# One vision-tower layer on one core: state space, norm attention and expert preparation as one program

## The chip, the cores and the metric

The kernel runs on one core of a Trainium2 chip. It computes two layers of a small vision tower for 8 images of 256 tokens with 512 features each (2048 tokens). A time is the device time of one execution in microseconds. The median of three runs of the kernel before is 1394.33 (1393.17 to 1401.54).

## The reference, cut to what matters

The change lies in the first layer. `h` has the shape 8 images (`c`) x 256 tokens x 512 positions (the feature axis).

```python
# state space: 64 complex terms for each token and image, x the complex coefficients
dt  = exp(log_dt);  w = -exp(log_w_real) + 1j * w_imag          # (256, 64)
K   = (w * dt)[:, :, None] * arange(512)
Cm  = x_complex * (exp(w * dt) - 1) / w                         # (8, 256, 64)
h   = 2 * real(einsum('chn,hnl->chl', Cm, exp(K)))              # (8, 256, 512)
# norm attention: norms and the sum run over the 256 tokens of an image
y   = layernorm(h);  q, k, v = split(y @ W + b, 3)              # W is 512 x 1536
h  += (q / norm(q, axis=1)) * sum(k / norm(k, axis=1) * v, axis=1)
# 8 experts of 352, top 2 by a softmax router, and a shared expert of 704
y   = layernorm(h)
h  += shared(y) + sum over the two chosen experts of score * expert(y)
```

Behind it come lightning attention and a feed-forward block with ternary weights. They are the same before and after, except that the root mean squares of the feed-forward weights (2 x 4 MB), which they use, are formed in the first layer.

## The kernel before, in words

Each stage is a program of its own for five engines and the transfer queues, with a barrier behind it. Inside a stage each engine's instructions stand in a written order, and semaphores tie the engines together. SP issues most loads and stores, ACT's queue the loads of the experts, POOL's queue the indirect transfers.

**`s4_stage`** (0 to 190.2). Tables: VectorE forms exponentials and coefficients for all 256 tokens in a chain of small instructions, ScalarE tanh, sines and exponentials (L287 ff). Sums: 16 steps of 16 tokens (called channels in the code). In a step VectorE multiplies four tables (L277 and the lines after) and adds two (L283), TensorE makes 32 small f32 products (L324; the trace counts 64 for each step), and ScalarE copies the result in four instructions (L312) into `hT`, features on the partitions and tokens along the columns. Two buffers alternate.

**`attn_stage`** (190.2 to 427.6). A load of 3 MB of weights, then four blocks of 512 tokens. `LayerNorm` (from L350) works on transposed data: POOL adds feature chunks in pairs, TensorE multiplies by a constant matrix for mean and variance, VectorE centres and scales, ScalarE squares and takes the root. q, k and v are f32 products of 512 columns in the loop over four feature chunks `fc` (L603). ScalarE copies (L622) and squares, VectorE sums k times v (L690), forms the coefficient and adds the update to `hT`. Beside this the second LayerNorm of the block before runs, split in fp16 high and low parts (POOL L453 makes the low one), ScalarE squares all weights of the experts (12 transfers of 1.5 MB) for one scale for each of the three weight kinds, and squares the feed-forward weights (8 transfers of 1 MB).

**`moe_stage`** (427.6 to 889). Preparation (to 482.6): norm scales, the last block's LayerNorm, transposes of all 16 token tiles on TensorE, stores of `h`, DMA transposes of the normed tokens into rows, six of the 66 weight pieces. A piece is 512 to 768 columns of f32 weights from DRAM: ScalarE scales it into an fp16 high part (L833), VectorE subtracts for the low part (L839). Then 18 slots (3 token blocks x 6 chunks of the shared expert): TensorE makes gate and up products (L100) and the down product of the slot before (L111), each as high x high, high x low, low x high; the other 60 pieces are converted beside them, four in each of the first 13 slots. VectorE's routing stands in three parts behind slots 1, 3 and 5: `shift`, `ranks`, `places`. POOL then writes the token list with 32 indirect transfers. Then 39 tiles of 128 routed tokens: an indirect gather, a DMA transpose, rise (L997), silu, a transpose of the hidden part, fall (L1010), a store.

After that follow `lightning_stage` (889 to 1265) and `ffn_stage`.

## Time and profile before

| | us |
|---|---|
| median of three runs | 1394.33 (1393.17 to 1401.54) |
| the profiled execution, its own time | 1403.15 |
| its span in the trace | 1401.4 |
| TensorE busy | 1086.8 (78%) |
| VectorE busy | 774.6 (55%) |
| ScalarE busy | 544.4 (39%) |
| POOL busy | 178.6 (13%) |
| mean granted TensorE clock | 0.905 |

All rows of the trace are in microseconds from the start of the span; DVE is VectorE, ACT ScalarE, POOL GpSimd, SP SyncE, PE TensorE, PEld its weight loads. L324 is line 324 of the kernel. Busy time of a matmul is modelled, and a busy engine isn't one at its peak. The granted clock is a share of 2.4 GHz, so 0.50 is 1.2 GHz.

### The profile page before, as it was taken

To read this page: it belongs to the slowest core of one execution; us is meant where nothing else is said; L and a number is where in the kernel's file an instruction comes from. 1 tells how busy PE (TensorE), PEld (TensorE's weight loads), DVE (VectorE), ACT (ScalarE), POOL (GpSimd) and SP (SyncE) were. 2 spreads that over 40 slices of the span, in tenths; PEclk is the share of its full clock that TensorE was granted. 3 is DMA by queue.
4 is the path that set the end of the run, shared out by engine and by line. 5 is a ranking of instruction groups with operands and counts; after the bars stand their busy time and mean duration, and the time that the engine had idled before them with its cause. 6 is when DMAs were issued, how large, how long until landed. Compare 5 with 4: busy or idle time off the path is not lost. (4 is left out here: it accounts for less than half of the span.)

```text
span 1401.4 us, 17325 instructions
## 1 busy us (share of the span) xinstructions
PE 1086.8 (78%) x6023; PEld 570.4 (41%) x6034; DVE 774.6 (55%) x1233; ACT 544.4 (39%) x980; POOL 178.6 (13%) x147
## 2 busy tenths in 40 slices
PE   0025539999983595779999999877998989984998
PEld 0025523444442242334455555433544535452443
DVE  7999932474543457553112212256776766377984
ACT  5524334667564342443232332252211120105763
POOL 0000031243222100720111111111101010000000
PEclk9986558999996698999999999988998999997999
DMA  2000050523436962564688778566424131112665
GB/s 72 0 0 0 0 210 0 205 110 120 171 144 148 251 170 85 139 177 125 154 174 183 180 175 183 188 228 195 91 62 104 46 76 31 31 31 62 133 132 109
DMA packets 196630, 164.54 MB, mean 117 GB/s; under 512 B 155920, under 2 KB 156432, under 8 KB 195024
## 3 DMA queue, kind: packets, MB, share of 16 engines
q1 hardware_dynamic: 178048, 118.49, 31.5%
q10 hardware_dynamic: 11808, 26.48, 6.8%
q0 software_dynamic: 6704, 18.64, 4.9%
q8 instruction: 44, 0.72, 0.2%
q14 instruction: 26, 0.21, 0.0%
HBM read 100.81 MB, written 25.99 MB: 90 GB/s over the span
## 5 line engine op out<-in xcount | busy, mean ns | idle before, releaser
L603 PE MATMUL at_ps<-xn,at_W 128*128 (+1 forms) x384 | 175.8, 617 | 7.9 <-DVE xn L444 7.9
L324 PE MATMUL s_ps<-s_G,s_E 128*64 128x64 f32 x1024 | 56.2, 304 | 130.6 <-DVE s_E L283 130.6
L997 PE MATMUL mo_ps<-mo_experts,mo_xT 128*128 x936 | 148.8, 316 | 3.1 <-DMA mo_xT<-mo_xg 3.1
L100 PE MATMUL mo_ps<-xn,shared_weights 128*128 128x512 f16 (+1 forms) x432 | 103.9, 396 | 48.1 <-DVE mo_hf L1215 32.9
L603 PEld LDWEIGHTS at_ps<-xn,at_W 128*128 128x128 f32 x384 | 75.9, 199 | 105.0 <-issue 105.0
L997 PEld LDWEIGHTS mo_ps<-mo_experts,mo_xT 128*128 128x128 f16 x936 | 92.4, 99 | 58.5 <-issue 3.8
L324 PEld LDWEIGHTS s_ps<-s_G,s_E 128*64 128x64 f32 x1024 | 53.4, 210 | 133.2 <-DVE s_E L283 133.2
L1232 DVE SCALAR_TENSOR_TENSOR mo_sir<-mo_ps,hidden_scale,mo_sir 128x352 f32<-128x352 f32 x39 | 22.8, 583 | 152.3 <-PE mo_ps L997 152.3
L1616 PE MATMUL li_ps<-li_px,li_W 128*128 128x512 f16 x384 | 87.5, 390 | 8.3 <-ACT li_qk L1420 8.3
L100 PEld LDWEIGHTS mo_ps<-xn,shared_weights 128*128 128x128 f16 (+1 forms) x432 | 43.4, 104 | 106.3 <-DVE mo_hf L1215 37.9
L1010 PE MATMUL mo_ps<-mo_experts,mo_hT 128*128 (+1 forms) x351 | 82.0, 379 | 0.8 <-DMA mo_hT<-mo_hdr 0.8
L839 DVE SCALAR_TENSOR_TENSOR mo_experts<-mo_raw,mo_ws,mo_experts 128x704 f16<-128x704 f32 (+1 forms) x48 | 46.7, 974 | 56.0 <-ACT mo_experts L833 55.1
L1885 PE MATMUL ff_pa<-ffn_rounded_weights,ff_xqT 128*128 128x512 bf16 x250 | 58.6, 386 | 23.3 <-DMA ff_xqT<-ff_xq 23.0
L1562 DVE TENSOR_TENSOR li_pt<-li_ps,li_mask 128x384 f32<-128x384 f32 x128 | 62.3, 549 | 21.8 <-PE li_ps L1639 21.4
L690 DVE CUSTOM_DVE_ANT_0 at_junk<-at_qkv 128x256 f32<-128x256 f32 x32 | 24.2, 794 | 85.2 <-ACT at_qkv L622 85.2
L312 ACT ACTIVATE hT<-s_ps 64x256 f32 x64 | 38.7, 605 | 70.7 <-PE s_ps L324 70.1
L938 POOL DMA_INDIRECT mo_xg<-x_rows,mo_lst x39 | 37.1, 951 | 225.7 <-DMA mo_xT<-mo_xg 172.3
L833 ACT ACTIVATE mo_experts<-mo_raw,mo_ws 128x704 f16<-128x704 f32 (+1 forms) x48 | 42.9, 896 | 58.0 <-DVE mo_experts L839 58.0
L1420 ACT ACTIVATE li_qk<-li_ps,li_bqk,li_product_scales 128x512 f32<-128x512 f32 x32 | 24.8, 775 | 99.0 <-PE li_ps L1616 99.0
L1616 PEld LDWEIGHTS li_ps<-li_px,li_W 128*128 128x128 f16 x384 | 38.2, 100 | 58.1 <-issue 15.9
L1894 PE MATMUL ff_po<-ffn_rounded_weights,ff_gqT 128*128 128x512 bf16 x251 | 59.0, 386 | 3.5 <-DMA ff_gqT<-ff_gq 3.1
L1360 POOL DMA_INDIRECT li_y<-tile_rows,places x32 | 30.5, 954 | 229.6 <-DVE h_tokens L1452 131.5
(302 smaller groups left out, 1890.4 us busy)
## 6 DMA issues: line engine op xcount, KB each, us to landing
at_moe_weights<-in_mo_wn SPq DMA_DIRECT2D x12, 1536.0 KB, 9.4
mo_raw<-in_mo_e ACTq DMA_DIRECT2D x32, 352.0 KB, 3.1
tile_rows<-mo_y SPq DMA_DIRECT2D x39, 256.0 KB, 2.6
at_ffn_weights<-in_ff_w SPq DMA_DIRECT2D x8, 1024.0 KB, 4.9
li_fw<-in_ff_w SPq DMA_DIRECT2D x32, 256.0 KB, 2.7
mo_raw<-in_mo_e ACTq DMA_DIRECT2D x16, 384.0 KB, 3.2
mo_raw<-in_mo_s ACTq DMA_DIRECT2D x16, 256.0 KB, 3.7
h_rows<-mo_ht ACTq DMA_DIRECT2D x16, 256.0 KB, 4.2
```

Of the source, the lines that this page charges most:

```text
L100: mm = nc.tensor.matmul(ps[0:rows, m], SW[:, a, f], x[:, b, kc], start=(kc + i == 0), stop=(kc == QD - 1 and i == 2))
L312: ins = a.activation(dst, ps[64 * ch:64 * ch + 64, w, :, :, :, odd], ACT.Copy)
L324: mm = nc.tensor.matmul(ps[half:half + 64, w, h // 2], Et[:, w, h, :], Gx[:, w, h], start=(n == 0), stop=(n == 1), skip_group_check=True)
L603: mm = nc.tensor.matmul(ps[:, p, m], W[:, kc, m * D + fc * P:m * D + fc * P + P], xn[:, bass.ds(t, 1), kc].squeeze(1), start=(kc == 0), st ...
L833: act.activation(hi, stage[:, j % 3, 0:size], ACT.Copy, scale=ws[:, m:m + 1]).then_inc(s_hi, 1)
L839: nc.vector.scalar_tensor_tensor(out=lo, in0=stage[:, j % 3, 0:size], scalar=ws[:, m:m + 1], in1=hi, op0=ALU.mult, op1=ALU.subtract).then_ ...
L997: mm = t_.matmul(bank, xT[i % 3][:, a, kc], AR[:, bass.ds(e, 1), b, f].squeeze(1), start=(kc + n == 0), stop=(kc == QD - 1 and n == 2))
L1010: mm = t_.matmul(ps[:, 2 + i % 2], hT_r[r, i % 3, 3 * a + c], AR[r, bass.ds(e, 1), b, f].squeeze(1), start=(c + n == 0), stop=(c == 2 and ...
L1562: v.tensor_tensor(pt[:, g % 2, j], sc[:, j, 0:SC], mask[:, fc, j], ALU.mult).then_inc(s_mk[j], 1)
L1616: mm = nc.tensor.matmul(dst, W[:, m, a, kc, fc * P:fc * P + P], x[:, b, kc], start=(kc + n == 0), stop=(kc == QD - 1 and n == 2))
L1885: mm = nc.tensor.matmul(pa[:, c], xqT[:, w, q], w1[:, q, c * 512:c * 512 + 512], start=(q == 0), stop=(q == QD - 1))
L1894: mm = nc.tensor.matmul(po[:, w], gqT[:, w, q], w2[:, q], start=(q == 0), stop=(q == FK - 1))
```

## The change

The three stages become one program, `front_stage`, without barriers inside. `hT` is replaced by `hS` (positions on the partitions, 64 of an image half at a time). `LayerNorm`, `router_products` and the three stages are deleted.

**At the start**, the 3 MB of q, k, v weights and the router's are loaded, ScalarE squares them (three squares, then a root) ahead of tanh and sine, and POOL splits them into fp16 high and low parts (nine instructions of 2048 columns) while VectorE makes the tables.

**The loop** runs over 8 pairs of steps (256 tokens each; a pair holds 32 tokens of all 8 images). A pair is turned by 16 TensorE transposes into PSUM with tokens on the partitions, VectorE takes mean and variance there and normalises, ScalarE and VectorE make high and low parts, two DMA transposes bring features back to the partitions, and q, k, v are made for the pair before the last one: 144 fp16 products of 256 columns (three for each f32 one) for a pair. TensorE's written order in an iteration: first step, half of q, k, v, second step, the other half, the turn. ScalarE copies q, k, v (twelve instructions) and squares q and k; POOL multiplies k and v and adds the three sums (ten instructions of 512 columns a pair). ScalarE also squares the expert weights in 42 pieces of 512 KB. Two more iterations carry q, k, v alone.

**Update in rows.** Norms and sums of all pairs give one coefficient matrix. For each image TensorE multiplies q (transposed, 128 columns) by a diagonal matrix and adds `hS` by products with the identity: two tiles of 128 tokens in rows. For each of the 16 tiles ScalarE copies, VectorE takes statistics and normalises, SP stores `h`, transposes the normed tile by DMA and stores it. Experts 4 and 5 (12 pieces) are converted ahead of this, the 18 pieces of the shared expert beside it.

**Slots.** 36 pieces are left, two a slot (none in one, three in the last two). The low part of a piece is made by VectorE or by POOL, which also scales its own pieces; ScalarE makes the high part. The logits stand in slots 0 and 2 and in the update, the routing is cut into ten parts behind slots 3 to 12, the top two come from maxima instead of all pairs of scores, and the token list comes from 32 small products with one-hot matrices, not from indirect transfers.

**Tile loop.** As before, with 32 loads of 256 KB of the feed-forward weights on ACT's queue and a ScalarE square of each; the few instructions for the two roots stand behind it.

```diff
-def s4_stage(nc, hT, prm, xri, cst, sem):
-class LayerNorm:
-def router_products(nc, ps, x, Wr):
-def attn_stage(nc, hT, xn, ones, eps, w_d, b_d, wn_d, wmax, fw_d, fsum, wr_d, lg, ln2_sems, sem):
-def moe_stage(nc, hT, xn, ones, eps, ln2_sems, wmax, fsum, finv, frs, wr_d, lg, keep, dram, e_d, s_d, id_d, tri_d, triu_d, tile_d, tok_d):
...
+def front_stage(nc, hS, parts, ones, eps, finv, frs, lg, keep, dram, prm, xri, cst, w_d, b_d, wr_d, wn_d, fw_d, e_d, s_d, id_d, tri_d, triu_d, iota_d, tok_d):
...
+            who = "vector" if len(pieces) % 5 in (1, 3) else "pool"
...
         @block.sync
...
+            for i in range(NPAIR):
+                for half in range(2):
+                    sp.wait_ge(s_xl, 2 * i + half + 1)
...
+                    sp.dma_start_transpose(xT[:, i % 2].rearrange("p s q f -> p (s q) f")[:, :, half * P:half * P + P], xr[:, half]).then_inc(s_xt[half], 16)
...
+            for n in range(NT + 1):
+                if n < NT:
+                    sp.wait_ge(s_he, n + 1)
+                    sp.dma_start(h_rows[n], ht[:, n % 4]).then_inc(s_hs[n % 4], 16)
+                if n:
+                    j = n - 1
+                    sp.wait_ge(s_xq, j + 1)
+                    sp.dma_start_transpose(parts[:, j // TT].rearrange("p s q f -> p (s q) f")[:, :, j % TT * P:j % TT * P + P], rows[:, j % 4]).then_inc(s_pt[j % 4], 16)
+                    sp.dma_start(x_rows[j], rows[:, j % 4]).then_inc(s_xs[j % 4], 16)
...
+        @block.gpsimd
...
+            for m in range(3):
+                raw, hi, low = (x.rearrange("p q f -> p (q f)") for x in (raww[:, m], W[:, m, 0], W[:, m, 1]))
+                g.tensor_scalar(raw, raw, wsa[:, m:m + 1], None, ALU.mult).then_inc(s_wp, 1)
+                pool.wait_ge(s_wp, 3 * m + 1)
+                g.tensor_copy(hi, raw).then_inc(s_wp, 1)
+                pool.wait_ge(s_wp, 3 * m + 2)
+                g.tensor_tensor(low, raw, hi, ALU.subtract).then_inc(s_wp, 1)
+            for i in range(NPAIR):
+                for half in range(2):
+                    f = slice(2 * half, 2 * half + 2)
+                    pool.wait_ge(s_sq[half], i + 1)
+                    if i == 0:
+                        g.tensor_tensor(acc3[:, 2, f], kq[:, half], vq[:, half], ALU.mult).then_inc(s_ac[half], 1)
+                        continue
+                    pool.wait_ge(s_ac[half], i)
+                    g.tensor_tensor(vq[:, half], kq[:, half], vq[:, half], ALU.mult).then_inc(s_kv[half], 1)
+                    g.tensor_tensor(acc3[:, 0, f], acc3[:, 0, f], q2[:, half], ALU.add)
+                    g.tensor_tensor(acc3[:, 1, f], acc3[:, 1, f], k2[:, half], ALU.add)
+                    pool.wait_ge(s_kv[half], i)
+                    g.tensor_tensor(acc3[:, 2, f], acc3[:, 2, f], vq[:, half], ALU.add).then_inc(s_ac[half], 1)
...
+                g.tensor_tensor(diag[:, c % 2], ident[:].unsqueeze(1).to_broadcast([P, QD, P]), coef[:, :, c].unsqueeze(2).to_broadcast([P, QD, P]), ALU.mult).then_inc(s_dg, 1)
...
+        @block.tensor
...
+            def step(s):
+                w = s % 2
+                pe.wait_ge(s_E, s + 1)
+                if s >= 2:
+                    pe.wait_ge(s_h, s - 1)
+                for g in range(GH):
+                    half = 64 * (g % 2)
+                    for n, Gx in enumerate((G1, G2)):
+                        mm = t_.matmul(hp[half:half + 64, w, g // 2], Et[:, w, g, :], Gx[:, w, g], start=(n == 0), stop=(n == 1), skip_group_check=True)
+                mm.then_inc(s_mm[w], 1)
+            def turn(i):
+                pe.wait_ge(s_h, 2 * i + 2)
+                pe.wait_ge(s_xf, 2 * i)
...
+                cols = slice(i * P, i * P + P)
+                for a in range(8):
+                    for half in range(2):
+                        r = slice(64 * half, 64 * half + 64)
+                        mm = t_.transpose(tr[:, half, a * 64:a * 64 + 64], hS[r, a].rearrange("p h c -> p (h c)")[:, cols], ident[r, r])
+                mm.then_inc(s_tr, 1)
+            def qkv(i, fc):
+                p = fc % 2
+                if fc == 0:
+                    pe.wait_ge(s_wp, 9)
+                    for half in range(2):
+                        pe.wait_ge(s_xt[half], 16 * i + 16)
+                pe.wait_ge(s_ev[p], 2 * i + fc // 2)
+                x = xT[:, i % 2]
+                for m in range(3):
+                    dst = ps[:, 4 + 2 * p + m // 2, m % 2 * TW:m % 2 * TW + TW]
+                    for kc in range(QD):
+                        for n, (a, b) in enumerate(((0, 0), (0, 1), (1, 0))):
+                            mm = t_.matmul(dst, W[:, m, a, kc, fc * P:fc * P + P], x[:, b, kc], start=(kc + n == 0), stop=(kc == QD - 1 and n == 2), skip_group_check=True)
+                mm.then_inc(s_mq[p], 1)
+            for i in range(NPAIR + 2):
+                n = i - 2
+                if i < NPAIR:
+                    step(2 * i)
...
+                if n >= 0:
+                    qkv(n, 0)
+                    qkv(n, 1)
...
+                if i < NPAIR:
+                    step(2 * i + 1)
+                if n >= 0:
+                    qkv(n, 2)
+                    qkv(n, 3)
+                if i < NPAIR:
+                    turn(i)
...
+            def update(c):
...
+                for fc in range(QD):
+                    q = qs[:, fc].rearrange("p n (h r c) -> p (n h) r c", r=2, c=B)
+                    for half in range(2):
+                        t_.matmul(up_bank(2 * c + half)[:, fc * P:fc * P + P], q[:, :, half, c], diag[:, c % 2, fc], start=True, stop=False, skip_group_check=True)
+                    for a in (2 * fc, 2 * fc + 1):
+                        for half in range(2):
+                            r = slice(64 * half, 64 * half + 64)
+                            mm = t_.matmul(up_bank(2 * c + half)[:, a * 64:a * 64 + 64], hS[r, a, :, c], ident[r, r], start=False, stop=True, skip_group_check=True)
...
         @block.scalar
...
+            for m in range(3):
+                act.wait_ge(s_wld[m], 16)
...
+                a.activation(junk, raww[:, m], ACT.Square, accum_out=wn[:, m:m + 1]).then_inc(s_wc, 1)
...
+            a.activation(wn[:], ps[:, 2, 0:4], ACT.Sqrt, scale=float(D)).then_inc(s_wc, 1)
             act.wait_ge(s_dve, N_FR)
...
+            def take_h(s):
+                w = s % 2
+                act.wait_ge(s_mm[w], s // 2 + 1)
+                a.activation(hS[:, :, 8 * s:8 * s + 8], hp[:, w].rearrange("p h c a -> p a h c"), ACT.Copy).then_inc(s_h, 1)
+            def take_qkv(i, fc):
+                p, half = fc % 2, fc // 2
+                act.wait_ge(s_mq[p], 2 * i + half + 1)
+                if p == 0 and i:
+                    act.wait_ge(s_ac[half], i)
+                for m, dst in enumerate((qs[:, fc, i], kq[:, half, p], vq[:, half, p])):
+                    src = ps[:, 4 + 2 * p + m // 2, m % 2 * TW:m % 2 * TW + TW].rearrange("p (r h c) -> p h r c", r=2, c=B)
+                    ins = a.activation(dst.rearrange("p (h r c) -> p h r c", r=2, c=B), src, ACT.Identity, scale=dq[:, m:m + 1], bias=bqk[:, m, fc:fc + 1])
+                ins.then_inc(s_ev[p], 1)
...
+            for n in range(NT + 1):
+                if n < NT:
+                    take_up(n)
+                if n:
+                    tile_high(n - 1)
...
+                for j in shared_pieces(n):
+                    high(j)
+                if n < NT:
+                    tile_std(n)
...
+                q = i - 2
+                if 0 <= q < 32:
+                    act.wait_ge(s_fl, 16 * q + 16)
+                    a.activation(fw[:], fw[:], ACT.Square, accum_out=fsq[:, q:q + 1]).then_inc(s_fq, 1)
+                    if q + 1 < 32:
+                        act.wait_ge(s_fq, q + 1)
+                        act.dma_start(fw[:], fw_d[:, (q + 1) * D:(q + 2) * D]).then_inc(s_fl, 16)
...
         @block.vector
...
+            for i in range(NPAIR + 1):
+                if i < NPAIR:
+                    step(2 * i)
...
+                if i:
+                    pair_means(i - 1)
+                    pair_norm(i - 1)
+                if i < NPAIR:
+                    step(2 * i + 1)
+                if i:
+                    pair_low(i - 1)
...
+            for n in range(NT + 1):
+                if n < NT:
+                    tile_means(n)
+                if n:
+                    tile_low(n - 1)
+                if n < NT:
+                    tile_norm(n)
+                for j in shared_pieces(n):
+                    if pieces[j][8] == "vector":
+                        low(j)
...
+                if s == 3:
                     shift()
+                if s == 4:
+                    first()
...
+                if s == 12:
+                    hot(1)
+                for j in slot_pieces(s):
+                    if pieces[j][8] == "vector":
+                        low(j)
```

## Rows read from the trace of the kernel before

**Rows 1.** Busy time by stage: window, us; busy us (count) PE, PEld, DVE, ACT, POOL; clock; DMA share; GB/s.
```profile
0.00:83.10 83.10, 0.00 (x0) 0.00 (x0) 73.11 (x72) 41.01 (x61) 0.20 (x4) 1.00 0.09 30
83.10:190.20 107.10, 56.24 (x1024) 53.44 (x1024) 93.68 (x80) 38.70 (x64) 0.00 (x0) 0.66 0.00 0
...
213.50:427.60 214.10, 197.34 (x504) 91.78 (x504) 100.74 (x176) 141.03 (x388) 52.20 (x25) 0.95 0.31 123
427.60:482.60 55.00, 22.67 (x97) 14.26 (x97) 20.46 (x27) 18.56 (x29) 12.11 (x6) 0.66 0.87 219
482.60:670.30 187.70, 149.49 (x660) 65.95 (x660) 99.34 (x158) 78.33 (x106) 39.44 (x36) 0.92 0.53 143
670.30:889.00 218.70, 215.64 (x1275) 125.37 (x1275) 43.37 (x79) 65.38 (x119) 33.16 (x35) 0.98 0.76 170
```

**Rows 2.** Timeline, tables: start, us, engine, line, operation, out<-in [idle before <-releaser].
```profile
18.07 1.28 ACT L291 ACT_TABLE_LOAD   x1
...
20.29 0.29 DVE L232 TENSOR_SCALAR s_t<-s_th 128x256 f32<-128x256 f32 x1 [2.69 <-ACT s_chf L292]
...
83.10 1.22 DVE L277 TENSOR_TENSOR s_E<-s_tab 128x1024 f32 x1 [0.45 <-DVE s_tab L227]
...
199.09 1.91 ACT L414 ACTIVATE at_ln<-at_ln 128x2048 f32<-128x2048 f32 x1 [9.71 <-DVE at_ln L409]
```

**Rows 3.** Transfers: name, queue, kind, count, KB each, median us from issue to landing.
```profile
at_W<-in_at_w SPq DMA_DIRECT2D x1, 3072.0 KB, 10.1
...
mo_xT<-mo_xg SPq DMA_TRANSPOSE x39, 4.3
```

**Rows 4.** Timeline, POOL beside VectorE.
```profile
299.22 0.41 DVE L690 CUSTOM_DVE_ANT_0 at_junk<-at_qkv 128x256 f32<-128x256 f32 x1
...
299.52 4.07 POOL L453 TENSOR_TENSOR xn<-at_ln,xn 128x2048 f32 x1 [10.90 <-DVE xn L448]
...
299.56 4.30 DVE L690 CUSTOM_DVE_ANT_0 at_junk<-at_qkv 128x256 f32<-128x256 f32 x1
...
306.14 1.26 POOL L395 TENSOR_TENSOR at_ln<-at_ln 128x512 f32<-128x512 f32 x1
...
445.64 1.59 POOL L422 TENSOR_TENSOR mo_ln<-mo_ln 128x512 f32<-128x512 f32 x1
```

**Rows 5.** Timeline, the sums: VectorE's first instruction of two steps.
```profile
95.78 1.22 DVE L277 TENSOR_TENSOR s_E<-s_tab 128x1024 f32 x1 [0.63 <-DVE s_E L283]
...
101.94 1.23 DVE L277 TENSOR_TENSOR s_E<-s_tab 128x1024 f32 x1 [0.27 <-DVE s_E L283]
```

**Rows 6.** Groups by line: names, count | busy us, mean ns | idle before, releaser.
```profile
L997 PE MATMUL mo_ps<-mo_experts,mo_xT 128*128 x936 | 148.8, 316 | 3.1 <-DMA mo_xT<-mo_xg 3.1
...
L324 PE MATMUL s_ps<-s_G,s_E 128*64 128x64 f32 x1024 | 56.2, 304 | 130.6 <-DVE s_E L283 130.6
...
L312 ACT ACTIVATE hT<-s_ps 64x256 f32 x64 | 38.7, 605 | 70.7 <-PE s_ps L324 70.1
...
L1773 DVE TENSOR_REDUCE ff_mx<-ff_gf 128x1 f32<-128x2048 f32 x16 | 36.6, 2286 | 6.1 <-ACT ff_gf L1855 6.1
...
L1639 PE MATMUL li_ps<-li_qk 32*128 32x128 f32 x256 | 32.4, 294 | 0.0
```

**Rows 7.** Windows: preparation while TensorE has only transposes, columns as in the first group.
```profile
454.00:460.00 6.00, 3.94 (x16) 2.72 (x16) 0.00 (x0) 2.00 (x5) 0.00 (x0) 0.50 1.13 289
```

**Rows 8.** Timeline, TensorE in shared slots.
```profile
533.65 2.77 PE L100 MATMUL mo_ps<-xn,shared_weights 128*64 128x512 f16 x6 [10.42 <-DVE mo_hf L1215]
...
563.89 2.74 PE L100 MATMUL mo_ps<-xn,shared_weights 128*128 128x512 f16 x6 [12.15 <-DVE mo_hf L1215]
...
649.22 2.75 PE L111 MATMUL mo_ps<-shared_weights,mo_hd 128*128 128x512 f16 x12
...
656.99 2.75 PE L111 MATMUL mo_ps<-shared_weights,mo_hd 128*128 128x512 f16 x12
```

**Rows 9.** Windows: 40 us of the tile loop, columns as in the first group.
```profile
720.00:760.00 40.00, 40.00 (x240) 23.26 (x239) 8.35 (x15) 11.58 (x22) 7.58 (x8) 1.00 0.83 185
```

More of the change, by code:

```diff
@@ L835, in low, with up_bank @@
-        def low(dve, j):
-            src, hi, lo, m, size, e = pieces[j]
-            dve.wait_ge(s_hi, j + 1)
-            nc.vector.scalar_tensor_tensor(out=lo, in0=stage[:, j % 3, 0:size], scalar=ws[:, m:m + 1], in1=hi, op0=ALU.mult, op1=ALU.subtract).then_inc(s_w, 1)
-        def slots():
-            for t in range(3):
-                for c in range(6):
-                    yield 6 * t + c, t, c
-        def copy_block(act, t):
-            act.wait_ge(s_dn, 6 * t + 6)
-            act.wait_ge(s_rt[t % 2], 128 * (t // 2) + 128)
-            for i in range(4):
-                ins = nc.scalar.activation(sums[t][:, i], acc[:, i], ACT.Copy, scale=kdn[:, 0:1])
-            ins.then_inc(s_sev, 1)
+        def up_bank(n):
+            c, half = n // 2, n % 2
+            return ps[:, 2 + 2 * (c % 2) + half]
@@ L916, in _ @@
             sp.wait_ge(s_ys[1], 16 * 19)
+            for b in range(4):
+                sp.wait_ge(s_hs[b], 16 * 4)
         @block.gpsimd
@@ new lines, in squares, with load @@
+            def squares(i, half):
+                for p in range(2):
+                    act.wait_ge(s_ev[p], 2 * i + half + 1)
+                f = slice(2 * half, 2 * half + 2)
+                a.activation(acc3[:, 0, f] if i == 0 else q2[:, half], qs[:, f, i], ACT.Square)
+                a.activation(acc3[:, 1, f] if i == 0 else k2[:, half], kq[:, half], ACT.Square).then_inc(s_sq[half], 1)
+            def load(rg):
+                if rg >= len(ring):
+                    return
+                src, raw = pieces[ring[rg]][0:2]
+                if rg == 0:
+                    for half in range(2):
+                        act.wait_ge(s_xt[half], 16 * NPAIR)
+                if rg >= 3:
+                    low_done(act, ring[rg - 3])
+                act.dma_start(raw, src).then_inc(s_raw[rg % 3], 16)
@@ new lines, in load_big, with high @@
+            def load_big(e):
+                act.dma_start(big[e][:], e_d[e]).then_inc(s_big[e], 16)
+            def high(j):
+                src, raw, hi, lw, m, size, e, rg, who = pieces[j]
+                if rg is not None:
+                    load(rg + 2)
+                if who == "vector":
+                    raw_loaded(act, j)
+                else:
+                    act.wait_ge(s_ps, count("pool", j))
+                if e == 5:
+                    lows_done(act, N45 // 2 - 1)
+                if e == 2:
+                    lows_done(act, LATER + 11)
+                if e == 3:
+                    lows_done(act, LATER + 17)
+                if e == 6:
+                    act.wait_ge(s_lm, 1)
+                if e == 7:
+                    act.wait_ge(s_sst, 16 * 2)
+                    act.wait_ge(s_hot, 2)
+                a.activation(hi, raw, ACT.Copy, scale=ws[:, m:m + 1] if who == "vector" else 1.0).then_inc(s_hi, 1)
@@ new lines, in _, with take_up @@
+            load(0)
+            load(1)
+            for j in range(9, N45):
+                high(j)
+            act.wait_ge(s_cc, 1)
+            a.activation(rt[:], n3[:, 0:2], ACT.Sqrt).then_inc(s_rt, 1)
+            def take_up(n):
+                act.wait_ge(s_up, n + 1)
+                if n == 0:
+                    lows_done(act, N45 - 1)
+                if n >= 4:
+                    act.wait_ge(s_hs[n % 4], 16 * (n // 4))
+                    act.wait_ge(s_xn, n - 3)
+                a.activation(ht[:, n % 4], up_bank(n), ACT.Copy).then_inc(s_he, 1)
@@ L1164, in places, with low @@
-            def places():
+            def low(j):
+                src, raw, hi, lw, m, size, e, rg, who = pieces[j]
+                dve.wait_ge(s_hi, j + 1)
+                v.scalar_tensor_tensor(out=lw, in0=raw, scalar=ws[:, m:m + 1], in1=hi, op0=ALU.mult, op1=ALU.subtract).then_inc(s_lv, 1)
+            for j in range(N45):
+                low(j)
+            for half in range(2):
+                dve.wait_ge(s_ac[half], NPAIR)
+            v.tensor_reduce(n3[:].rearrange("p m q c -> p (m q) c"), acc3[:].rearrange("p m q (g c) -> p (m q) c g", c=B), AX.X, ALU.add).then_inc(s_cc, 1)
```

1461 lines of the change are left out of this document (679 added, 782 removed).

## The prediction

> **What bounds the kernel now.** I read the table by stages first, then the chain of waits, then the timeline inside each stage that the change touches. The chain that ended last reaches back only into the final stage, so it says nothing of the part that is rewritten; the stage table does [rows 1]. The change replaces everything up to the tile loop, which starts at 670.3. Four stretches lie there. Tables, to 83.1: VectorE is busy 73.1 of 83.1 and TensorE has nothing. Sums, to 190.2: VectorE 93.7 of 107.1, TensorE half idle at a mean clock of 0.66. Norm attention, to 427.6: TensorE 197.3 of 214.1 at 0.95. Preparation, to 482.6: nobody is busy half the time, the transfers are (share 0.87). Then 18 shared slots, 187.7 us, TensorE 149.5. So TensorE idles while VectorE makes tables and sums, and VectorE idles half the time while TensorE multiplies: there is something to overlap. The rest, from 670.3, is the same code after as before.
>
> The profiled execution took 1403.15 (span 1401.4); the median shown is 1394.33, 0.6% less. I sum savings against the former and take them off the latter. In this kernel about 1% (14 us) separates a change from none.
>
> **Tables.** VectorE waits 2.69 for ScalarE and starts its next chain at 20.29 [rows 2]. Now ScalarE first squares three 1 MB weights. 3 MB landed in 10.1 [rows 3], so the last is there at about 13.5; a square of 2048 columns takes 1.91 [rows 2] and closes with about 0.2; a small product, a table load of 1.28 [rows 2] and the root bring this to 18.1, and another load, tanh and the sines to about 22.1: 1.9 late. The VectorE part itself is unchanged, 62.8 us from there to the first product at 83.10.
>
> New beside it is POOL: it splits the weights, three times a scaling, a copy and a subtraction of 2048 columns. The trace shows what POOL does to VectorE: while a POOL subtraction of 4.07 runs, a VectorE instruction that takes 0.41 just before takes 4.30; and POOL's 512-column sum that needs 1.26 takes 1.59 when VectorE holds it off [rows 4]. They take turns, an instruction each. A subtraction is 4.07. No row has a one-input POOL instruction: from half of that, 2.0, to 4.07; I take 3.0, the middle, as the two-input row is the only near one. POOL's work is 12.2 + 6 x 3.0 = 30; about 6 of it falls into VectorE's wait and its two reciprocals, so 24 is added (18 to 31). First product: 83.1 + 1.9 + 24 = 109.
>
> The Trainium skill (SBUF — State Buffer, Who interferes with whom) says that any POOL instruction that reads SBUF holds off a VectorE one with two SBUF inputs; the trace agrees for two-input POOL work (0.41 to 4.30), and no row shows one-input work. Its GPSIMD Engine Reference (3.1) gives 1.03 cycles an element at 1.2 GHz for one input, an estimate of 1.8 us; by it the lock would add about 17, and my result be 7 lower.
>
> **Loop over 8 pairs of 16 channels.** VectorE's part of a step is five instructions in 6.2 us (95.78 to 101.94 for the next) [rows 5], TensorE's 56.2/16 = 3.5 [rows 6]. ScalarE copies a step in one instruction, some 0.9, instead of four of 0.6 [rows 6]. The first two iterations carry no q, k, v: 12.3, then 19 (two steps, the wait for the turn, 4.5 of statistics and normalising). TensorE begins the third at 109 + 31.3 + 6.2 = 146.5.
>
> From there each iteration has on TensorE two steps (7.0), 16 turns (sixteen of 128 columns took 3.94 at a clock of 0.50 [rows 7]; of 64 columns I take 2.7) and 144 products of 256 columns. The 352-column f16 products run at 148.8/936 = 159 ns each with their loads hidden [rows 6]; 256 columns give 110 at the same rate, 15.9 us. Sum 25.6. The second step waits for VectorE: after the turn come statistics 1.8, the root on ScalarE, normalising 1.5 (two passes of 512 columns each, at 2.29 for 2048 [rows 6], and small instructions between), the step 6.2 and about two POOL turns of 1.26, some 13.5 after the iteration began plus ScalarE's wait, against TensorE's 11.4: 2 of wait. VectorE in all has 12.3 + 3.7 + 1.4, POOL 10 instructions of 1.26: together 30, of which some 4 overlap, just under TensorE's 27.6. The clock: turns and steps run where the clock was low (0.66 in the sums, and 0.50 while TensorE only transposed [rows 1, 7]); I charge one cold restart, 1.5. So 29 for each of six: 320.5. ScalarE (two copies 1.8, twelve of q, k, v at 0.6 at most [rows 6], squares 2.4, high parts 1.2, five weight norms at half of 1.91 and 0.2: 18.5) hides in 29, as do two 256 KB transposes (median 4.3 [rows 3]) that have a whole iteration; that cover goes only if an iteration fell below 18.5, and then ScalarE sets it.
>
> Then a wait of 4 for the last weight norms on ScalarE, and two more pairs at 16: 356.5. Copies and squares of the last half 3.5, POOL's five sums 6.3, a reduction of 3072 columns 3.4 (by the same row), coefficient and diagonal 1.8: 371.5. Experts 4 and 5 are converted beside this.
>
> **Update in rows.** A channel group takes TensorE 8 products of 128 columns and 16 of 64, two passes each: 16 x 0.127 + 32 x 0.055 [rows 6] = 3.8 at full clock, up to 7.6 at half, for two tiles. ScalarE has 2.3 a tile (copy, high part, one weight piece, root), VectorE 2.5, POOL's turns 1. Transfers: 256 KB each of h, x, a weight piece and a transpose. In the preparation now these went at 219 GB/s at 0.87 [rows 1]; 1 MB at about 260 is 4.0. I take 4.0 a tile (3.1 by the engines alone, 6 if nothing overlaps), 17 turns and 6 to fill: 74. 445.5.
>
> **Shared slots.** Now 10.4 each. VectorE's routing stops TensorE for 10.4 and 12.2 [rows 8], and 60 pieces are converted in a chain of two engines. After, 36 pieces are left, two a slot, and the routing is cut into parts of at most 3 us. The last slots now carry two pieces and run 7.8 apart (649.22 to 656.99 [rows 8]). 17.5 x 7.77 = 136, two logit groups and the list 10, two copies of a block 7, half a microsecond of POOL turns in each 9: 162, about 607.5. The old list of 32 scattered writes goes; it was beside other work.
>
> **Tile loop.** ScalarE gets 32 loads and squares of 256 KB (0.8 each; it is busy 12 of 40 [rows 9]). The transfers' share of 0.83 rises by about 0.12: no room for more. TensorE stays the bound; 2 us with the few instructions after it. Saving 670.3 - 607.5 - 2 = 61; 1403 - 61 = 1342, on the median's scale **1333**.
>
> **Rivals.** (1) *The clock stays low in the loop: slower.* For: steps and turns are the work at which it was 0.66 and 0.50 [rows 1, 7], and they recur every 8 us of dense products. Against: the shared slots, with gaps of 2 us, ran at 0.92, and a mean TensorE share above 0.85 is ahead. At 1.2 GHz a pair's products take 31 instead of 15.9: less the wait and the restart that I already charge, 11 more in six iterations and 15 in two, 96; 1429. It decides once two thirds of the products run so. The Trainium skill (TensorE: Matmul & The Clock Gate, Part 4) states that transposes do not count as activity for the clock; the 0.50 of [rows 7] agrees. By that rule the turns give time to cool in each iteration, and full cooling is this rival. Chance 0.08.
>
> (2) *VectorE and POOL never overlap: no change.* Each iteration 32.5 instead of 29 (21 more), tables 7, and 1.5 more in each slot (27): 1388. For: nearly all of VectorE's work here has two inputs. Against: statistics and normalising read PSUM, and waits are left to POOL. 0.14.
>
> (3) *Row tiles in series*: 7 a tile, 51 more, 1384. The buffers of four speak against it. 0.06.
>
> (4) *Everything overlaps*: lock 6 less, no restart 9, rows 14, slots 9: 1295. 0.12.
>
> (5) *The overlap is not there*, because TensorE's written order holds q, k, v behind late steps: the sums keep their 107 [rows 1], and 127 of products and 56 of turns and statistics follow. 290 instead of the 247 from 109 to 356: 43 more, 1376, within the range. 0.05.
>
> **Numbers.** The forecast, with the bounds of its terms (tables 6 or 7, rows 14 down and 30 up, slots 10), spans 1300 to 1370 and has 0.55. Under 1380, faster by over 1%: 0.55, 0.12, 0.03 of (5) and half of (2) and (3), 0.80; slower: (1) and a little of (3), 0.09; the rest, 0.11, within. The range of 8 in 10 reaches down past (4) and up past (2): 1285 to 1398.
>
> **What would show it.** First VectorE product near 109 and VectorE instructions stretched to POOL's length before; iterations of 29 with a granted clock near 1; first slot near 445; slots of 8 to 9 without a 10 us stop; tile loop at 607 and 216 to 220 long. Wrong if the clock between 146 and 356 is under 0.75, if products are as far apart as in (2), or if the tile loop grows past 225.

## The result and the profile after

The changed kernel takes 1379.12 us (median of 4 runs, 1372.39 to 1385.37) against 1393.75 for the kernel before in its runs beside it: a ratio of 0.9876 (95% interval 0.9839 to 0.9914), 1.2% faster. The forecast was faster by 61 us, 4.4%; the measured gain is 15. The time lies inside the range of 8 in 10 (1285 to 1398), which was wide enough to hold a change from nothing to 8%. The profiled execution took 1385.37 with a span of 1383.6, 17.8 less than that of before.

First the busy time by stage after the change, with the columns of [rows 1]: tables; the first two pairs; one iteration of the loop; the wait for the coefficients; the update in rows; slots; tile loop; the unchanged rest.

```profile
0.00:107.30 107.30, 0.56 (x2) 0.50 (x2) 100.90 (x83) 49.88 (x72) 35.17 (x13) 1.00 0.15 54
107.30:145.86 38.56, 16.26 (x288) 15.18 (x288) 33.60 (x35) 13.97 (x24) 0.00 (x0) 0.67 0.42 128
...
218.21:248.66 30.45, 22.75 (x288) 20.23 (x289) 20.10 (x20) 17.16 (x33) 12.85 (x9) 0.84 0.54 121
...
359.50:377.50 18.00, 0.00 (x0) 0.00 (x0) 13.82 (x9) 5.30 (x9) 8.83 (x7) 0.59 0.09 29
377.50:465.40 87.90, 76.17 (x449) 65.15 (x450) 34.16 (x73) 26.06 (x55) 35.94 (x28) 0.50 0.60 161
465.40:653.70 188.30, 151.68 (x751) 67.69 (x749) 73.90 (x130) 67.10 (x99) 87.68 (x49) 0.90 0.33 101
653.70:879.80 226.10, 220.39 (x1289) 126.55 (x1289) 43.33 (x79) 85.20 (x180) 34.89 (x37) 0.99 1.02 207
879.80:1383.60 503.80, 439.16 (x2460) 217.60 (x2459) 335.62 (x637) 159.42 (x213) 30.32 (x32) 0.93 0.38 102
```

Up to the update the forecast's marks hold within 6 us, and then they don't:

| mark | forecast | measured |
|---|---|---|
| first product of VectorE | 109 | 107.3 |
| third iteration begins | 146.5 | 145.9 |
| six iterations done | 320.5 | 319.0 |
| last product of q, k, v | 356.5 | 359.5 |
| update begins | 371.5 | 377.5 |
| first slot | 445.5 | 465.4 |
| tile loop begins | 607.5 | 653.7 |

The slots take as long as before (188 us, before 187.7 in [rows 1]), though TensorE has no long routing stop any more: other stops took its place. TensorE after, at the two ends of the slots (rows of logits in between left out):

```profile
483.43 8.04 PE L100 MATMUL fr_ps<-xn,shared_weights 128*128 128x512 f16 x24 [10.41 <-ACT mo_si L886]
...
639.78 5.30 PE L111 MATMUL fr_ps<-shared_weights,mo_hd 64*128 64x512 f16 x12 [11.80 <-DVE mo_hd L1286]
653.70 13.79 PE L653 MATMUL fr_ps<-mo_experts,mo_xT 128*128 x72 [8.61 <-DMA mo_xT<-mo_xg]
```

Stops of 10.41 and 11.80, at other places, stand where [rows 8] had 10.42 and 12.15. The brackets name ScalarE and VectorE, but these had waited themselves, and what they waited for leads to POOL. Its own rows at that time, in the timeline:

```profile
477.47 2.04 POOL L460 TENSOR_SCALAR mo_raw<-mo_raw,at_ws 128x704 f32<-128x704 f32 x1 [6.49 <-DMA mo_raw<-in_mo_e]
479.48 0.67 POOL L469 TENSOR_TENSOR shared_weights<-mo_raw,shared_weights 128x256 f16<-128x256 f32 x1
490.08 2.04 POOL L460 TENSOR_SCALAR mo_raw<-mo_raw,at_ws 128x704 f32<-128x704 f32 x1 [9.93 <-DMA mo_raw<-in_mo_e]
492.09 1.52 POOL L469 TENSOR_TENSOR mo_experts<-mo_raw,mo_experts 128x704 f16<-128x704 f32 x1
...
633.46 2.20 POOL L460 TENSOR_SCALAR mo_raw<-mo_raw,at_ws 128x768 f32<-128x768 f32 x1 [5.55 <-DMA mo_raw<-in_mo_e]
635.63 1.51 POOL L469 TENSOR_TENSOR mo_experts<-mo_raw,mo_experts 128x704 f16<-128x704 f32 x1
```

POOL waits 5 to 10 us for the transfer of its next piece (L460) while the piece before, already in two parts but for a subtraction of 0.7 to 1.5 (L469), stands behind that wait.

In the loop the timeline shows a wait of 7.7 that the forecast had put at 2. First ScalarE, then VectorE, then TensorE, in one iteration (from its second step to the next one's):

```profile
232.43 0.61 ACT L749 ACTIVATE at_k<-at_k 128x512 f32<-128x512 f32 x1
232.95 1.04 ACT L714 ACTIVATE mo_wn<-mo_wn 128x1024 f32<-128x1024 f32 x1
...
237.68 1.06 ACT L714 ACTIVATE mo_wn<-mo_wn 128x1024 f32<-128x1024 f32 x1 [2.04 <-DMA mo_wn<-in_mo_wn]
...
239.74 0.29 ACT L725 ACTIVATE at_std<-at_mv,eps 128x2 f32<-128x2 f32 x1
```

```profile
232.25 0.30 DVE L1068 BATCH_NORM_AGGREGATE at_mv<-at_stats 128x2 f32<-128x6 f32 x2
240.12 0.17 DVE L1073 RECIPROCAL at_std<-at_std 128x2 f32<-128x2 f32 x1 [7.58 <-ACT at_std L725]
```

```profile
218.21 3.74 PE L510 MATMUL fr_ps<-s_G,s_E 128*64 128x64 f32 x64 [7.87 <-DVE s_E L1057]
221.88 8.41 PE L537 MATMUL fr_ps<-at_xT,at_W 128*128 128x256 f16 x72
230.22 0.71 PE L522 MATMUL fr_ps<-ro_ident,h_features 64*128 64x64 f32 x16
230.87 2.13 PE L510 MATMUL fr_ps<-s_G,s_E 128*64 128x64 f32 x64
232.93 8.03 PE L537 MATMUL fr_ps<-at_xT,at_W 128*128 128x256 f16 x72
248.66 3.74 PE L510 MATMUL fr_ps<-s_G,s_E 128*64 128x64 f32 x64 [7.70 <-DVE s_E L1057]
```

The mean and variance are there at 232.5, the root of 0.29 comes at 239.74, because three squares of expert weights with a wait for their transfers stand ahead of it on ScalarE. The step behind the wait takes 3.74, at a granted clock of 0.50 (218.21 to 221.90), the other step 2.13, at 1.00 (230.90 to 233.00).

In the update TensorE's timeline repeats one pattern, four times for an image:

```profile
379.83 1.24 PE L574 MATMUL fr_ps<-up_diag,at_q 128*128 128x128 f32 x4
381.00 1.22 PE L578 MATMUL fr_ps<-ro_ident,h_features 64*128 64x64 f32 x8
382.15 1.24 PE L574 MATMUL fr_ps<-up_diag,at_q 128*128 128x128 f32 x4
```

2.32 a group (379.83 to 382.15), 9.3 an image, at a granted clock of 0.50. The eight images fill 74 of the 87.9. Of the rest nearly 12 are waits for POOL's diagonal, which stands in POOL's order behind pieces of weights that were late; the longest is

```profile
442.39 1.21 PE L574 MATMUL fr_ps<-up_diag,at_q 128*128 128x128 f32 x4 [7.01 <-POOL up_diag L478]
```

### The profile page after: what moved, and what is told of

The parts are those of the page before. It is cut to its first block and busy times, and to the rows that moved or that the text cites. A ratio compares the mean times of both kernels' runs of the same rounds, so it can differ in the third digit from the quotient of the medians.

```text
span 1383.6 us, 19372 instructions
## 1 busy us (share of the span) xinstructions
PE 1076.5 (78%) x7252; PEld 644.1 (47%) x7252; DVE 765.8 (55%) x1182; ACT 529.7 (38%) x886; POOL 315.8 (23%) x218
## 3 DMA queue, kind: packets, MB, share of 16 engines
q10 hardware_dynamic: 17280, 52.70, 12.7%
## 5 line engine op out<-in xcount | busy, mean ns | idle before, releaser
L510 PE MATMUL fr_ps<-s_G,s_E 128*64 128x64 f32 x1024 | 49.2, 279 | 147.7 <-DVE s_E L1057 147.7
L653 PE MATMUL fr_ps<-mo_experts,mo_xT 128*128 x936 | 148.7, 317 | 13.5 <-DMA mo_xT<-mo_xg 13.4
L537 PE MATMUL fr_ps<-at_xT,at_W 128*128 128x256 f16 x1152 | 134.0, 280 | 1.1 <-ACT at_v L741 1.1
L653 PEld LDWEIGHTS fr_ps<-mo_experts,mo_xT 128*128 128x128 f16 x936 | 91.9, 99 | 71.3 <-issue 19.3
L537 PEld LDWEIGHTS fr_ps<-at_xT,at_W 128*128 128x128 f16 x1152 | 114.4, 100 | 18.2 <-ACT at_v L741 1.4
L1318 DVE SCALAR_TENSOR_TENSOR mo_sir<-fr_ps,hidden_scale,mo_sir 128x352 f32<-128x352 f32 x39 | 22.7, 583 | 163.4 <-PE fr_ps L653 133.8
L100 PE MATMUL fr_ps<-xn,shared_weights 128*128 128x512 f16 (+1 forms) x432 | 100.4, 391 | 14.4 <-ACT mo_si L886 14.4
L666 PE MATMUL fr_ps<-mo_experts,mo_hT 128*128 (+1 forms) x351 | 82.0, 379 | 0.8 <-DMA mo_hT<-mo_hdr 0.8
L460 POOL TENSOR_SCALAR mo_raw<-mo_raw,at_ws 128x512 f32<-128x512 f32 (+3 forms) x27 | 51.1, 1892 | 107.5 <-DMA mo_raw<-in_mo_e 67.4
L111 PE MATMUL fr_ps<-shared_weights,mo_hd 128*128 128x512 f16 (+1 forms) x216 | 52.2, 393 | 13.6 <-DVE mo_hd L1286 13.6
L1757 PE MATMUL li_ps<-li_Wo,li_qk 128*128 128x512 f32 x128 | 56.0, 595 | 1.9 <-ACT li_qk L1528 1.9
```

The source lines that it names most:

```text
L100: mm = nc.tensor.matmul(ps[0:rows, m], SW[:, a, f], x[:, b, kc], start=(kc + i == 0), stop=(kc == QD - 1 and i == 2))
L111: mm = nc.tensor.matmul(acc[:, i], hd[0:rows, a, i * P:i * P + P], SW[0:rows, b, f], start=(c + n == 0), stop=(c == 5 and n == 2))
L460: g.tensor_scalar(raw, raw, ws[:, m:m + 1], None, ALU.mult).then_inc(s_ps, 1)
L510: mm = t_.matmul(hp[half:half + 64, w, g // 2], Et[:, w, g, :], Gx[:, w, g], start=(n == 0), stop=(n == 1), skip_group_check=True)
L537: mm = t_.matmul(dst, W[:, m, a, kc, fc * P:fc * P + P], x[:, b, kc], start=(kc + n == 0), stop=(kc == QD - 1 and n == 2), skip_group_chec ...
L653: mm = t_.matmul(bank, xTr[i % 3][:, a, kc], AR[:, bass.ds(e, 1), b, f].squeeze(1), start=(kc + n == 0), stop=(kc == QD - 1 and n == 2))
```

## The experiments

All ratios are to the kernel before, each with its 95% interval; the change alone has 0.9876 (0.9839 to 0.9914).

**The root ahead of the squares.** `held` is the second half of the iteration before's squares.

```diff
                 if 1 <= i <= NPAIR:
                     pair_std(i - 1)
+                for j in held:
+                    norm(j)
...
-                for j in todo[cut:]:
-                    norm(j)
```

> Edit: in the loop ScalarE forms the root of the pair before it squares the second half of an iteration's expert weights, not behind it; the same instructions otherwise. Theory (ScalarE's written order sets the iteration: VectorE waits 7.6 of the 30.5 for the root, and TensorE 7.7 for the step behind it): iterations of 24 to 26, the update begins 20 to 28 us earlier (at 350 to 357, not 377.5), and the whole is near 1357. Rival (VectorE and POOL in turns set it): they have 20.1 + 12.9 = 33 of busy time in an iteration, so the wait moves to VectorE's own instructions, iterations stay at 29 to 30.5 and the whole at 1373 to 1379.

Measured: 1353.98, ratio 0.9666 (0.9615 to 0.9717). Iterations take 23 to 27 us and the update begins at 353.2. VectorE's wait falls from 7.58 to

```profile
222.80 0.17 DVE L1079 RECIPROCAL at_std<-at_std 128x2 f32<-128x2 f32 x1 [1.37 <-ACT at_std L725]
```

So the iteration was set by ScalarE's order, and turns between VectorE and POOL, whose busy times add up to 33, are not what held it at 30.5.

**POOL subtracts first.**

```diff
-                if follows and follows[0] - j <= 2:
+                if follows and follows[0] - j <= 0:
                     scale(follows[0])
```

> Edit: POOL makes the low part of a piece before it scales its next piece, not behind it, wherever the next one stands. Theory (POOL waits for a transfer with a finished piece behind it, ScalarE's next load waits for that piece, so transfer, scaling and subtraction run in series): the stalls of 10.4 and 11.8 at the first and last slots mostly go, the slots take 165 to 172 instead of 188, the whole is 1357 to 1365. Rival (three buffers and transfers of 3 us or more set the pace of the pieces, whatever POOL's order): slots of 183 to 190, the whole 1374 to 1381. Second rival (scaling late is as bad as subtracting late, since ScalarE's high part waits for it): slots over 190, the whole above 1381.

Measured: 1366.59, ratio 0.9764 (0.9693 to 0.9835); slots of 174.6, from 188.3. The theory's mechanism holds, but both figures fell just short of the forecast: the stop of 11.8 at the last slot shrinks to 1.39, and in the first slots pieces still wait for their transfers, with a stop of 5.84.

**Dense products before the update.**

```diff
+            for j in range(84):
+                t_.matmul(ps[:, 1], W[:, j % 3, 0, j % QD, 0:P], W[:, 0, 0, 0], start=True, stop=True)
```

> Edit: 84 f16 products of 512 columns into an unused bank fill TensorE's 18 us of waiting before the update; nothing else changes. Theory (the update's own work, f32 products of 64 and 128 columns against an identity and a diagonal, does not hold the clock): the clock is 1 when the update begins and back at 0.50 inside it, the update takes 80 to 88, the whole 1371 to 1379. Rival (it only starts cold, after 18 us of waiting, and a warm start lasts): 4.6 us an image instead of 9.3, update 45 to 65, the whole 1340 to 1358.

Measured: 1377.43, ratio 0.9846 (0.9797 to 0.9894); the update takes 87.4. The windows of this run, columns as above, are the 84 products, the update's first 2 us, the next 4 and then 5:

```profile
360.00:378.00 18.00, 18.00 (x84) 8.04 (x82) 13.90 (x9) 5.31 (x9) 8.75 (x7) 1.00 0.09 30
378.13:380.30 2.17, 2.17 (x13) 1.98 (x13) 0.00 (x0) 0.00 (x0) 2.17 (x2) 1.00 0.00 0
380.30:384.60 4.30, 4.30 (x26) 3.93 (x24) 0.00 (x0) 0.00 (x0) 1.79 (x2) 0.88 0.00 0
384.60:390.00 5.40, 5.40 (x29) 4.66 (x28) 1.60 (x5) 1.90 (x4) 1.16 (x1) 0.50 0.30 96
```

and its products, in the timeline, first at the high clock, then at the low one:

```profile
378.13 1.11 PE L577 MATMUL fr_ps<-up_diag,at_q 128*128 128x128 f32 x4
379.18 1.17 PE L581 MATMUL fr_ps<-ro_ident,h_features 64*128 64x64 f32 x8
...
389.30 1.24 PE L577 MATMUL fr_ps<-up_diag,at_q 128*128 128x128 f32 x4
390.47 1.22 PE L581 MATMUL fr_ps<-ro_ident,h_features 64*128 64x64 f32 x8
```

The theory's number came true, but these rows change its reason: at a granted clock of 1.00 (2.4 GHz) the four records with the diagonal take 1.11 and the eight of h 1.17, at 0.50 (1.2 GHz) 1.24 and 1.22. The clock does fall under this work, and that hardly matters here. It is not so for every f32 product: the step of the loop took 3.74 at 0.50 and 2.13 at 1.00. Weight loads are busy 1.98 of 2.17.

**Dense products between.**

```diff
+                    for j in range(2):
+                        t_.matmul(ps[:, 1], AR[:, 4, 0, j * P:j * P + P], AR[:, 4, 0, 512:1024], start=True, stop=True)
```

> Edit: as the run with the 84 products before, and eight f16 products of 512 columns more in each image's update (two behind each group of the products with the diagonal). Theory (dense f16 work among the f32 products holds the clock): an image takes 4.6 + 1.7 = 6.4, the update 55 to 66 instead of 88, the whole 1350 to 1362. Rival (the f32 work pulls the clock down all the same): 9.3 + 2 to 3.4 an image, the update 90 to 105, the whole 1382 to 1396.

The edit also has TensorE wait for the tile that the added products read; that cost nothing, the update began at 377.2.

Measured: 1400.39, ratio 1.002 (0.9996 to 1.0045); the update takes 110.3 at a clock of 0.50 from its third image on. The rival holds. An image takes 12.7 at 0.50, the upper end of what the rival gave; the update is longer than its 90 to 105 by the waits, which it left out. The first image, still at 1.00, takes 10.4, not the theory's 6.4: the clock would not have saved the update.

**Neighbouring columns.**

```diff
-                            mm = t_.matmul(up_bank(2 * c + half)[:, a * 64:a * 64 + 64], hS[r, a, :, c], ident[r, r], start=False, stop=True, skip_group_check=True)
+                            mm = t_.matmul(up_bank(2 * c + half)[:, a * 64:a * 64 + 64], hS[r, a].rearrange("p h c -> p (h c)")[:, c * P:c * P + P], ident[r, r], start=False, stop=True, skip_group_check=True)
```

and the same for q.

> Edit: the update's products read their stationary operand from 128 neighbouring columns, not from every 8th (h) or 16th (q) one; the same count and shapes, but other columns, so that the tokens of the result are mixed up. Theory (weight loads bound the update: TensorE's loads are busy 85 to 95% of it, and the turn's load of the same 64x128 from neighbouring columns takes a third, 41 ns against 129): an image takes 4.5 to 6 instead of 9.3, the update falls to 50 to 66, set by transfers and the other engines, the whole is 1355 to 1365. Rival (an f32 load costs that much however it is read, and the low clock does the rest): 9 an image, the update 85 to 88, the whole 1374 to 1381.

Measured: 1376.85, ratio 0.9842 (0.9809 to 0.9875); the update takes 85.1. The stride is not the cause; the rival's number holds, though not its low clock, by the run above. The groups of weight loads by shape (count | busy us, mean ns | idle), in this run, where the turn's loads (L522) read neighbouring columns too:

```profile
L577 PEld LDWEIGHTS fr_ps<-ro_ident,h_features 64*128 64x128 f32 x256 | 29.8, 319 | 7.2 <-issue 7.2
L573 PEld LDWEIGHTS fr_ps<-up_diag,at_q 128*128 128x128 f32 x128 | 29.6, 321 | 34.6 <-issue 30.0 <-ACT up_h L846 1.4
L522 PEld LDWEIGHTS fr_ps<-ro_ident,h_features 64*128 64x128 f32 x128 | 5.3, 158 | 3.1 <-ACT h_features L720 2.0 <-issue 1.1
```

Busy time over count gives 116, 231 and 41 ns a load. An f32 product has two records, each with its load; a transpose has one. The 231 is not the price of a load of 128 x 128: in the kernel before, the router's f32 products have the same stationary operand and 8 moving columns, and 32 of them with their loads take, in the timeline,

```profile
297.99 4.26 PEld L469 LDWEIGHTS at_stat<-at_Wr,at_ln 128*128 128x128 f32 x32 [1.52 <-DVE at_ln L442]
297.99 4.36 PE L469 MATMUL at_stat<-at_Wr,at_ln 128*128 128x8 f32 x32 [0.69 <-DVE at_ln L442]
```

or 0.14 a record. The moving columns count too.

**h by transposes.** In the update each half's h is turned by eight transposes into its own bank, q times the diagonal goes to another, and VectorE adds:

```diff
+                        mm = t_.transpose(up_bank(n)[:, a * 64:a * 64 + 64], hS[r, a, :, c], ident[r, r])
...
+                        mm = t_.matmul(q_bank(n)[:, fc * P:fc * P + P], q[:, :, half, c], diag[:, c % 2, fc], start=True, stop=True, skip_group_check=True)
...
+                v.tensor_tensor(ht[:, n % 4], q_bank(n), ht[:, n % 4], ALU.add).then_inc(s_he, 1)
```

> Edit, on the changed kernel alone: in the update h is brought into rows by transposes (as in the pair's turn) into a bank of its own, not by f32 products with the identity added to those of q; VectorE adds the two banks' results (one more instruction of 512 columns a tile). Theory (TensorE bounds the update, and each of its f32 products costs by its 128-column stationary operand, 0.29 for 128 columns, 0.146 for 64, whatever the clock and the stride): the 32 records of 0.146 become 16 of 0.05 to 0.07, an image 5.4 to 5.8 instead of 9.3, the update 56 to 68 instead of 87.8, the whole 1352 to 1362. Rival (transfers of 1 MB a tile, or the pieces of the shared expert beside it, are next behind TensorE): the update 72 to 82, the whole 1364 to 1374.

Measured: 1354.95, ratio 0.9695 (0.9657 to 0.9732). From the first product with the diagonal (373.8) to the first slot it takes 64 us; the first tile's transposes, 1.07, now stand ahead of the wait for the coefficients. Of the 64, 50 are the images; the longest of the rest are two waits for POOL's diagonal, 5.67 and 7.03. In the timeline a tile is now

```profile
379.00 1.15 PE L581 MATMUL fr_ps<-ro_ident,h_features 64*128 64x64 f32 x8
380.08 2.13 PE L587 MATMUL fr_ps<-up_diag,at_q 128*128 128x128 f32 x8
```

So TensorE's work set the stage, and with half the records for h it is shorter. One miss: eight strided transposes take 1.15, 0.14 each, not 0.05 to 0.07; an image takes 6.3. The forecast of the total came true because a transpose has half the records. The eight of the first tile ran at a granted clock of 1.00 and took hardly less:

```profile
357.54 1.07 PE L581 MATMUL fr_ps<-ro_ident,h_features 64*128 64x64 f32 x8 [1.66 <-ACT at_v L750]
```

So the low clock is not what separates them from the 0.71 for sixteen in the loop's turn. What remains is their stride or their order: here eight of the same half follow each other, in the turn the halves alternate.

**The split of the weights off POOL.**

```diff
-                g.tensor_scalar(raw, raw, wsa[:, m:m + 1], None, ALU.mult).then_inc(s_wp, 1)
...
+                a.activation(W[:, m, 0], raww[:, m], ACT.Copy, scale=wsa[:, m:m + 1]).then_inc(s_wh, 1)
...
+                v.scalar_tensor_tensor(out=W[:, m, 1], in0=raww[:, m], scalar=wsa[:, m:m + 1], in1=W[:, m, 0], op0=ALU.mult, op1=ALU.subtract).then_inc(s_wp, 1)
```

> Edit: the split of the q, k, v weights in the tables is made by ScalarE (three high parts) and VectorE (three low parts, behind its last table) instead of nine POOL instructions. Theory (POOL's 35 us of instructions hold VectorE off, which costs the 24 us by which the first product comes later than before): VectorE's first step begins at 83 + 1.9 + 6.9 + a little = 91 to 94 instead of 107.3, and the whole falls by 13 to 16, to 1363 to 1366. Rival (the later start is due to ScalarE's squares ahead of the tanh, not to POOL): 107 + 5, the whole 1380 to 1386.

Measured: 1363.47, ratio 0.9743 (0.9707 to 0.9779). VectorE's timeline in this run, its three low parts and its first product of the loop:

```profile
83.27 6.88 DVE L1037 SCALAR_TENSOR_TENSOR at_W<-at_raw,at_weight_scales,at_W 128x2048 f16<-128x2048 f32 x3
90.07 1.22 DVE L1048 TENSOR_TENSOR s_E<-s_tab 128x1024 f32<-128x1024 f32 x1
```

90.1 instead of 107.3. Against 83.10 [rows 2] that is the 6.9 of the added work and nothing else: POOL's instructions had cost 24, as charged, and ScalarE's squares ahead of the tanh, charged at 1.9, nothing.

**Two of them, and the large loads on another queue.**

> Edit: the early root and POOL's low part ahead of its scaling, both. If the two losses are separate stretches: 24 + 14 below the change, the whole 1338 to 1346. If the update or the transfers take back what the loop gives: 1350 to 1358.

Measured: 1342.33, ratio 0.9591 (0.9542 to 0.964): the two losses add up. Its slots take 181.5, seven more than with POOL's order alone. Most of that is one stop in the first slots, 11.51 instead of 5.84: ScalarE waits there 15.9 for a piece of 352 KB, and the longest landing of such a piece is 27.5, while a load of 2.2 MB stands in the same queue.

```diff
+            sp.wait_ge(s_up, NT)
+            sp.dma_start(big[1][:], e_d[1]).then_inc(s_big[1], 16)
...
-                    load_big(1)
```

> Edit: as the run with both, and the two loads of 2.2 MB for experts 1 and 2 go by SP's queue, no longer ahead of the 352 KB pieces on ScalarE's queue. Theory (the pieces wait in the queue behind the large load: 5.8 and 8.3 in the first slots): 8 to 12 less than the run with both, the whole 1328 to 1336. Rival (the 16 transfer engines are shared, so a piece waits as long from another queue): within 3 of the run with both.

Measured: 1332.26, ratio 0.9534 (0.9504 to 0.9564); slots of 169.6, against 181.5 in the run with both. In place of the 11.51 no stop inside the slots is longer than 3.25, and the longest landing of a piece falls from 27.5 to 13.5: a small piece waited behind the 2.2 MB in its own queue, and less beside it in another.

**All of them.**

> Edit: the early root, POOL's low part first, the two large loads by SP's queue and the weight split on ScalarE and VectorE, together. If the four losses are separate: 1332 - 16 = 1313 to 1319. If the earlier start of the loop is given back to the expert weights' squares, whose transfers then start no earlier than before: 1322 to 1330.

Measured: 1313.98, ratio 0.9394 (0.9358 to 0.943): the four losses are separate.

> Edit: the four of the run before and the turned update. Theory of the turned update as it stands there: 20 to 30 less than the run with the four, 1287 to 1297. Rival (the shared expert's pieces or transfers set the shorter update): 6 to 14 less, 1303 to 1311.

Measured: 1284.71 (1281.83 to 1287.32, 6 runs), ratio 0.9186 (0.9157 to 0.9215). That is 29 less than the run with the four, as the theory said, and a little under the time it gave. This version beats the kernel before by 8% and the change by 7%.

## Why the prediction was wrong

The direction was right, the size was not: the tile loop began 46 us later than forecast (653.7 against 607.5), 40 of them from two terms of the sum.

**Tables** held: 107.3 for 109, and the run with the split elsewhere shows that POOL's work was the reason. Some of it is luck: POOL's nine instructions took 35, not 30 (a scaling 5.6 and a copy 1.9 where I had 3.0 for each), and added the 24 all the same; the 1.9 for ScalarE did not come.

**Loop**: the sum held (319.0 for 320.5), its working did not, and that is luck. The turn took 0.71 at full clock, not 2.7, so TensorE had 22.7 to do, not the 25.6 I gave it; and "ScalarE hides in 29" counted its busy time (18.5, measured 17.2) and not its order. The wait of 7.7, for which I had 2, filled the place of the time that the turns saved. The cold restart of 1.5 I had charged without a row for it; the step behind the wait took 1.6 more than the other, and the products behind that step 0.4 more (8.41 for 8.03). With the root moved, an iteration is 23 to 27, so my rival of no overlap between VectorE and POOL is out. The rival of a clock that stays low is out as well: the loop ran at 0.84.

**Coefficients**: 18 for 15.

**Update in rows** is the first term that failed: 87.9, not 74. I took 0.127 for a product of 128 columns and 0.055 for one of 64 from [rows 6], and from that 3.8 an image. Those rows have smaller stationary operands (32 rows by 128 columns, 128 by 64), and the 0.055 is from a stretch at a clock of 0.66, so it is no price at full clock. Here the operands are 128 by 128 and 64 by 128, a record takes 0.26 to 0.29 and 0.146, a group 2.32, an image 9.3. My bound at half the clock ("up to 7.6") came nearer, but for a reason that the rows of the run with dense products exclude, and I took transfers (4.0 a tile) as the limit, where TensorE needs 4.65. This gives some 10 of the 13.9; the waits for POOL's diagonal, which I had not followed either, took more than the 6 to fill and the one turn that I had left for such things. The Trainium skill (TensorE: Matmul & The Clock Gate, LDWEIGHTS (loading the stationary operand)) says that a load costs by its columns, not by its rows, 128 columns an estimated 107 ns. The trace comes near that for 64 rows by 128 columns (116 ns) and, under the router's products of the kernel before, for 128 rows (4.26 for 32 loads, 133 ns); the 231 under the products with the diagonal and the 41 under the turn's one-record transposes it does not give. By the rule I would have left the row with 64 columns aside, but still trusted the one with 32 rows. Neither operand alone gives the price: the same stationary operand with 8 moving columns takes 0.14, the same 128 moving columns with 32 rows 0.127, both together 0.26 to 0.29.

**Slots** are the second, and the larger: 188.3, not 162. I counted each engine's work and its turns; I did not follow a piece through ScalarE's queue, POOL's scaling, ScalarE's copy and POOL's subtraction, where POOL's written order puts the wait for the next transfer ahead of the subtraction that frees a buffer. Two edits of order, POOL's and the large loads', took the slots to 169.6 (with the early root in the same run). What is left over the 162 is less than one stop that the sum did not have: a wait of 12 before the first routed tile, since the gather stands in POOL's order behind its last pieces.

**Tile loop**: by the same marks 226.1, before 222.8; I had said 2 more. (Both count to the end of the last routed product, 879.8 and 893.1; the 216 to 220 of the forecast ended at 889.) The unchanged rest was 503.8, and 497.5 to 504.6 over the other runs, before 508.3: its 4.5 is no gain of the change that I can tell from spread.

Three rivals (1376, 1384 and 1388) lay near the time, but none had its mechanism: VectorE and POOL did overlap, a row tile took 4.65 of TensorE and not 7, and q, k, v were done at 359.5, where the rival without overlap has them 43 later than 356.

Left open: why an f32 record with 128 x 128 stationary and 128 moving columns takes 0.26 to 0.29 at either clock, and whether the transposes' 0.14 in the update is due to their stride or to their order.

## What to carry to other kernels

Where work is moved into one program, go through each engine's written order and ask what stands behind every wait for a transfer; a short instruction that others need (a root of 0.29, a subtraction of 1.5) goes ahead of it. Price a short product by a row in which both operands have its shape, and see how the same product runs at the other clock before blaming the clock. Small transfers with a reader soon behind them don't go into a queue behind large ones.

## What the runs showed of the hardware that I had not expected

POOL's scaling of 2048 columns by a scalar for each partition took longer (5.6) than its subtraction with two inputs (4.1), and its copy took 1.9. While it scales, a VectorE instruction with a single input is held too: after the change the timeline has

```profile
30.54 5.60 POOL L434 TENSOR_SCALAR at_raw<-at_raw,at_weight_scales 128x2048 f32<-128x2048 f32 x1
```

```profile
30.87 5.42 DVE L1009 TENSOR_SCALAR s_r<-s_t 128x256 f32<-128x256 f32 x1
```

where an instruction of that size takes 0.29 [rows 2]. And TensorE can be busy without a break while its granted clock falls from 1.00 to 0.50: in the run with dense products before the update it was busy 4.30 of 4.30 at a mean of 0.88 and then 5.40 of 5.40 at 0.50, all f32 products of 64 and 128 columns. With f16 products of 512 columns among them the clock fell too, in the second image (8.00 of 8.00 busy from 392 to 400, at 0.56).
